# Cross-attention scores: sixteen 32x32 fp32 products a batch for twelve block-diagonal products of split operands

### What is the reference?

```python
def _L0_xattn_ref(query, key, value, mask, Wq, bq, Wk, bk, Wv, bv, Wo, bo):
    q = _split_heads(query @ Wq + bq)
    k = _split_heads(key @ Wk + bk)
    v = _split_heads(value @ Wv + bv)
    scores = jnp.einsum('bhqd,bhkd->bhqk', q, k) / math.sqrt(DK)
    scores = jnp.where(mask[:, None, :, :] == 0, jnp.float32(-1000000000.0), scores)
    p = jax.nn.softmax(scores, axis=-1)
    x = jnp.einsum('bhqk,bhkd->bhqd', p, v)
    x = x.transpose(0, 2, 1, 3).reshape(query.shape[0], -1, D)
    return x @ Wo + bo
...
x = x + _L0_xattn_ref(_layernorm(x), ctx_1024, ctx_1024, mask_BxSxS2_ik0, ...)
x = x + _L0_attn_ref(_layernorm(x), L0_attn_Wqkv, L0_attn_Wout)
x = x + _L0_ffn_ref(_layernorm(x), ...)
```

### Which lines change?

A batch's scores become sixteen products, one a head: the 32 rows of the head in Q as they lie are the weights (32x32), the 32 rows of K are streamed (257 columns), both plain fp32. The head's place in the rows of the array is j, its place in the columns is g, and the four j write four different PSUM banks. All sixteen of a batch follow one projection block, and the waits for them stand ahead of that block's last product. K is evacuated once, by ScalarE. The expansion on GpSimd and the low parts of Q and K are gone. The products with V go to two of the scores' banks.

```diff
-def product3(eng, out, w_hi, w_lo, m_hi, m_lo):
+def product3(eng, out, w_hi, w_lo, m_hi, m_lo, before_last=None):
 
     last = None
     for c in range(C):
         for k, (w, m) in enumerate(((w_hi, m_hi), (w_hi, m_lo), (w_lo, m_hi))):
+            if before_last is not None and c == C - 1 and k == 2:
+                before_last()
             last = eng.matmul(out, w(c), m(c), start=(c == 0 and k == 0), stop=(c == C - 1 and k == 2))
     return last
...
-        kt_hi = sb("kt_hi", [P, 2, C, 2, KEYS + 1], F32R)
-        kt_lo = sb("kt_lo", [P, 2, C, 2, KEYS + 1], F32R)
+        kt = sb("kt", [P, 2, C, 2, KEYS])
         v = w["v"]
         mask_raw = sb("mask_raw", [P, 2, KEYS], I32)
         mask = sb("mask", [P, 2, 2, KEYS])
         qt = sb("qt", [P, 2, C, 64])
-        qb_hi = sb("qb_hi", [P, 2, C, P], F32R)
-        qb_lo = sb("qb_lo", [P, 2, C, P], F32R)
...
-        PROJ, SC, PT, OUT = (0, 1), (2, 3, 4), (5, 6), 7
+        PROJ, SC, PT = (0, 1), (2, 3, 4, 5), (6, 7)
+        VALUES, OUT = (SC[0], SC[2]), SC[1]
...
-        SCORES_AFTER = ((0, (0, 1)), (0, (2, 3)), (1, (0, 1)), (1, (2, 3)))
-
-        def bank(g, h, par):
-
-
-            return SC[(h * C + g + (2 if par else 0)) % 3]
+        SCORES_AFTER = {0: 0, 2: 1}
+        ROWS_AFTER = ((0, (0, 1)), (0, (2, 3)), (1, (0, 1)), (1, (2, 3)))
...
-                wait(sp, qb_ready, (p - 1) * 8)
+                wait(sp, sc_mm, (p - 1) * 8)
...
-        @block.gpsimd
-        def _(pool):
-            def expand(p, par, h, nth):
-                if h == 0:
-                    pool.wait_ge(q_in[par], nth * 16)
-                wait(pool, sc_mm, (p * 2 + (h - 1)) * 4)
-                for j in range(HG):
-                    r = slice(j * DK, (j + 1) * DK)
-                    pool.tensor_tensor(qb_hi[r, h, :, r], qt[r, par, :, h * S:(h + 1) * S],
-                                       one[r].unsqueeze(1).to_broadcast([DK, C, S]), ALU.mult).then_inc(qb_hi_done, 1)
-                for j in range(HG):
-                    r = slice(j * DK, (j + 1) * DK)
-                    pool.wait_ge(qb_hi_done, (p * 2 + h) * 4 + (j + 1))
-                    pool.tensor_tensor(qb_lo[r, h, :, r], qt[r, par, :, h * S:(h + 1) * S],
-                                       qb_hi[r, h, :, r].bitcast(F32), ALU.subtract).then_inc(qb_ready, 1)
...
-                        act.activation(kt_hi[:, par, n, :, 0:NK], ps[:, PROJ[n % 2], :].rearrange(
-                            "p (h k) -> p h k", h=2), ACT.Identity, bias=w["bk"][:, n:n + 1]).then_inc(k_hi_done, 1)
+                        act.activation(kt[:, par, n, :, 0:NK], ps[:, PROJ[n % 2], :].rearrange(
+                            "p (h k) -> p h k", h=2), ACT.Identity, bias=w["bk"][:, n:n + 1]).then_inc(k_done, 1)
...
-                        dve.tensor_tensor_reduce(sm[:, h, g, :], ps[:, bank(g, h, par), 0:KEYS],
+                        dve.tensor_tensor_reduce(sm[:, h, g, :], ps[:, SC[g], 0:KEYS],
...
-                def k_low(n):
-
-                    if not project:
-                        return
-                    dve.wait_ge(k_hi_done, p * 4 + (n + 1))
-                    dve.scalar_tensor_tensor(kt_lo[:, par, n, :, 0:NK], ps[:, PROJ[n % 2], :].rearrange(
-                        "p (h k) -> p h k", h=2), w["bk"][:, n:n + 1], kt_hi[:, par, n, :, 0:NK].bitcast(F32),
-                        ALU.add, ALU.subtract).then_inc(k_done, 1)
...
-                    dve.tensor_tensor(ot[:, :, at:at + S], ps[:, OUT, 0:P].rearrange("p (g q) -> p g q", g=C),
+                    dve.tensor_tensor(ot[:, :, at:at + S], ps[:, VALUES[h], 0:P].rearrange("p (g q) -> p g q", g=C),
...
-                    k_low(n)
-                    mask_rows(*SCORES_AFTER[n])
+                    mask_rows(*ROWS_AFTER[n])
...
+                    ready = (lambda: scores_ready(SCORES_AFTER[n])) if attend and n in SCORES_AFTER else None
                     if not project:
...
+                                     lambda c: cx_hi[:, par, c, :], lambda c: cx_lo[:, par, c, :],
+                                     before_last=ready)
...
-                def scores(h, groups):
+                def scores_ready(h):
+
+                    b = (p - 1) * 2 + h
+                    if h == 0:
+                        pe.wait_ge(q_in[1 - par], q_count())
+                        pe.wait_ge(k_done, p * 4)
+                        wait(pe, o_done, b)
+                        if par == 1:
+                            wait(pe, x2_done, p // 2 if isinstance(p, int) else loop[0])
+                    wait(pe, masked, b * 4)
+
+                def scores(h):
                     if not attend:
                         return
-                    b = (p - 1) * 2 + h
-                    if groups[0] == 0:
-                        pe.wait_ge(qb_ready, b * 4 + 4)
-                        if h == 0:
-                            pe.wait_ge(k_done, p * 4)
-                    for g in groups:
-
-                        first = par == 0 and h == 0 and g == 0
-                        wait(pe, masked, b * 4 if first else b * 4 + (g - 2))
-                        out = ps[:, bank(g, h, par), 0:KEYS + 1]
-                        k_hi, k_lo = kt_hi[:, 1 - par, g, h, :], kt_lo[:, 1 - par, g, h, :]
-                        pe.matmul(out, qb_hi[:, h, g, :], k_hi, start=True, stop=False)
-                        pe.matmul(out, qb_hi[:, h, g, :], k_lo, start=False, stop=False)
-                        pe.matmul(out, qb_lo[:, h, g, :], k_hi, start=False, stop=True).then_inc(sc_mm, 1)
+                    for j in range(HG):
+                        r = slice(j * DK, (j + 1) * DK)
+                        for g in range(C):
+                            i = pe.matmul(ps[g * S:(g + 1) * S, SC[j], 0:KEYS], qt[r, 1 - par, g, h * S:(h + 1) * S],
+                                          kt[r, 1 - par, g, h, :], start=True, stop=True)
+                        i.then_inc(sc_mm, 1)
...
-                    wait(pe, o_done, b)
-                    if par == 1 and h == 0:
-
-                        wait(pe, x2_done, p // 2 if isinstance(p, int) else loop[0])
+                    pe.wait_ge(masked, p * 8)
                     for g in range(C):
                         for kc in range(2):
                             for j in range(HG):
                                 f = g * P + j * DK
-                                i = pe.matmul(ps[j * DK:(j + 1) * DK, OUT, g * S:(g + 1) * S],
+                                i = pe.matmul(ps[j * DK:(j + 1) * DK, VALUES[h], g * S:(g + 1) * S],
                                               v[:, 1 - par, 2 * h + kc, f:f + DK],
-                                              pt[:, h, kc, f:f + DK], start=(kc == 0), stop=(kc == 1))
+                                              pt[:, h, kc, j * P + g * S:j * P + (g + 1) * S],
+                                              start=(kc == 0), stop=(kc == 1))
...
-                    scores(*SCORES_AFTER[n])
+                    if n in SCORES_AFTER:
+                        scores(SCORES_AFTER[n])
...
```

More of the change, by code:

```diff
@@ L453, in phase_b @@
         gate = sb("gates", [1, 2 * C])
-        one = sb("one", [P, 1])
         ps = ctx.enter_context(nc.psum_tensor("b_ps", [P, 8, 512], F32))
-        PROJ, SC, PT, OUT = (0, 1), (2, 3, 4), (5, 6), 7
+        PROJ, SC, PT = (0, 1), (2, 3, 4, 5), (6, 7)
+        VALUES, OUT = (SC[0], SC[2]), SC[1]
         q_in = [sem("q_in0"), sem("q_in1")]
         mask_in, x_in, bo_in = sem("mask_in"), sem("x_in"), sem("bo_in")
-        zeroed, bk_ready = sem("zeroed"), sem("bk_ready")
-        qb_hi_done = sem("qb_hi_done")
-        mask_ready, qb_ready = sem("mask_ready"), sem("qb_ready")
+        bk_ready, mask_ready = sem("bk_ready"), sem("mask_ready")
         ctx_in, cx_done = w["ctx_in"], w["cx_done"]
         proj_mm = sem("proj_mm")
-        k_hi_done, k_done, v_done = sem("k_hi_done"), sem("k_done"), sem("v_done")
+        k_done, v_done = sem("k_done"), sem("v_done")
         sc_mm, masked, exp_done = sem("sc_mm"), sem("masked"), sem("exp_done")
@@ L615, in step @@
                     evac(n)
-                    exps(*SCORES_AFTER[n])
+                    exps(*ROWS_AFTER[n])
                 pt_out(0)
@@ L738, in step @@
                     quad_out()
-            bk_cols = w["bk"][:].unsqueeze(2).unsqueeze(3).to_broadcast([P, C, 2, 2])
             for par in range(2):
[L742 to L746, removed]
+                dve.tensor_copy(kt[:, par, :, :, NK:],
+                                w["bk"][:].unsqueeze(2).unsqueeze(3).to_broadcast([P, C, 2, 1])).then_inc(bk_ready, 1)
             dve.wait_ge(bo_in, 16)
@@ L762, in project_block @@
                 def project_block(n):
+                    ready = (lambda: scores_ready(SCORES_AFTER[n])) if attend and n in SCORES_AFTER else None
                     if not project:
+                        if ready is not None:
+                            ready()
                         return
@@ L777, in project_block @@
```

(12 more changed lines are left out.)

### What does the profiler show before the change?

One profiled execution on the slowest core, in us unless ns is written; L12 is line 12 of the kernel. 1 busy time (PEld: TensorE's weight loads), 2 busy tenths in 40 slices (PEclk: granted clock), 3 DMA queues, 4 the chain that ended last, 5 costly groups with the idle time before them and its releaser, 6 DMA issues. The chain is left out here.

```text
span 2721.9 us, 62171 instructions
## 1 busy us (share of the span) xinstructions
PE 2635.6 (97%) x23072; PEld 2161.8 (79%) x23072; DVE 1522.3 (56%) x4741; ACT 1056.4 (39%) x2326; POOL 615.4 (23%) x1138
## 2 busy tenths in 40 slices
PE   6999999999999999999999999999998899999998
PEld 5888888888888888888888888888886777777776
DVE  8546555655555556555555554555555565545545
ACT  3333333333333333334333333343335443443442
POOL 2022222222222222222222222222222221212222
PEclk9999999999999999999999999999998999999999
DMA  5421121111111211211112111111122011110101
GB/s 189 144 89 52 50 71 55 50 66 55 55 50 50 73 53 50 66 59 51 50 50 75 51 50 66 60 50 50 54 70 101 17 48 47 46 46 7 39 31 47
DMA packets 80058, 162.33 MB, mean 60 GB/s; under 512 B 9476, under 2 KB 25860, under 8 KB 80004
## 3 DMA queue, kind: packets, MB, share of 16 engines
q1 hardware_dynamic: 80004, 161.59, 17.8%
HBM read 136.39 MB, written 25.17 MB: 59 GB/s over the span
## 5 line engine op out<-in xcount | busy, mean ns | idle before, releaser
L549 POOL TENSOR_TENSOR b_qb_hi<-b_qt,b_one 32x128 fp32r<-32x128 f32 x512 | 209.9, 410 | 1427.1 <-PE b_ps L801 1392.0
L673 DVE SCALAR_TENSOR_TENSOR b_kt_lo<-b_ps,bk,b_kt_hi 128x512 fp32r<-128x512 f32 x256 | 192.5, 752 | 578.1 <-ACT b_kt_hi L584 572.7
L62 PE MATMUL b_ps<-wv_hi,split_hi 128*128 128x512 f32 x1024 | 428.4, 418 | 0.0
L62 PE MATMUL b_ps<-split_hi,wk_hi 128*128 128x512 f32 x1024 | 404.6, 395 | 3.3 <-PEq L151 1.7
L62 PE MATMUL b_ps<-wv_hi,split_lo 128*128 128x512 f32 x1024 | 405.2, 396 | 0.0
L62 PE MATMUL b_ps<-wv_lo,split_hi 128*128 128x512 f32 x1024 | 404.5, 395 | 0.0
L62 PE MATMUL b_ps<-split_lo,wk_hi 128*128 128x512 f32 x1024 | 404.1, 395 | 0.0
L62 PE MATMUL b_ps<-split_hi,wk_lo 128*128 128x512 f32 x1024 | 403.9, 394 | 0.0
L601 ACT ACTIVATE b_pr<-b_sm,b_low 128x257 f32<-128x257 f32 x512 | 257.8, 505 | 295.9 <-DVE b_low L664 295.9
L591 ACT COPY v<-b_ps 128x512 f32<-128x512 f32 x256 | 150.3, 587 | 563.0 <-PE b_ps L62 563.0
L584 ACT ACTIVATE b_kt_hi<-b_ps,bk 128x512 fp32r<-128x512 f32 x256 | 176.5, 690 | 342.1 <-PE b_ps L62 342.1
(11 more groups left out here) (177 smaller groups left out, 4526.6 us busy)
## 6 DMA issues: line engine op xcount, KB each, us to landing
raw<-ctx_dram SPq DMA_DIRECT2D x128, 514.0 KB, 4.1
b_mask_raw<-mask_dram SPq DMA_DIRECT2D x256, 64.2 KB, 1.8
raw<-x_scratch SPq DMA_DIRECT2D x16, 1024.0 KB, 5.8
a_x<-x_dram SPq DMA_DIRECT2D x8, 1024.0 KB, 5.1
q_scratch<-v SPq DMA_DIRECT2D x8, 1024.0 KB, 4.4
b_qt<-q_scratch SPq DMA_DIRECT2D x64, 128.0 KB, 2.1
b_x<-x_dram SPq DMA_DIRECT2D x32, 256.0 KB, 2.7
x_scratch<-row SPq DMA_DIRECT2D x32, 256.0 KB, 2.0
```

Of the source, the lines that this page charges most:

```text
L62: last = eng.matmul(out, w(c), m(c), start=(c == 0 and k == 0), stop=(c == C - 1 and k == 2))
L549: pool.tensor_tensor(qb_hi[r, h, :, r], qt[r, par, :, h * S:(h + 1) * S], one[r].unsqueeze(1).to_broadcast([DK, C, S]), ALU.mult).then_inc ...
L673: dve.scalar_tensor_tensor(kt_lo[:, par, n, :, 0:NK], ps[:, PROJ[n % 2], :].rearrange("p (h k) -> p h k", h=2), w["bk"][:, n:n + 1], kt_hi ...
```

### How fast was the old version?

| | us |
|---|---|
| measured time, median of 3 | 2723.32 (2722.46 to 2723.76) |
| span of the profiled execution | 2721.9 |
| TensorE busy | 2635.6 (97%), 23072 products |
| VectorE busy | 1522.3 (56%) |
| ScalarE busy | 1056.4 (39%) |
| GpSimd busy | 615.4 (23%) |
| idle of GpSimd ahead of the Q expansion, line 549 | 1427.1 |
| busy of the second evacuation of K on VectorE, line 673, 256 times | 192.5 (752 ns each) |
| busy of the first evacuation of K on ScalarE, line 584, 256 times | 176.5 (690 ns each) |

### Faster or slower?

New time over old: 0.9721, so faster.

The changed kernel takes 2648.01 us (median of 4, 2646.36 to 2648.91) where the kernel before takes 2722.89 us in the same set of runs: a ratio of 0.9721, 95% interval 0.9708 to 0.9735, or 75 us less. The profiled execution has a span of 2646.4 us.

What follows compares the result with a forecast made beforehand. TensorE was taken to bound the cross-attention: 0.8 us of new score products for 1.46 us removed, 0.66 x 128 = 85 us less, 2723 to 2638 us. The stated forecast was 2642 us, range 2605 to 2735 us.

Steps and rivals of the forecast that it cites:

- TensorE's queue sets the time of the cross-attention: Cross-attention: TensorE's products stand back to back, so what its queue does per batch moves the end; 85 us less.
- The removed products cost 1.46 us a batch: Cross-attention scores: twelve full-array products start 0.12 us apart, 1.46 us removed 128 times, 187 us in all.
- Sixteen tiles run together and cost 0.8 us a batch: New score products: about 0.44 us streaming, 0.15 us stagger, and about 0.1 us each to leave and return to full-array products.
- four row groups run together: New score products: row groups with their own banks overlap like column tiles, so sixteen need about 0.44 us; held likely.
- The feared way to a slower kernel: Scores: row groups do not overlap in two-pass fp32, sixteen take 1.95 us, about 2786 us; chance of slower 0.18.
- The sum: Cross-attention: 0.8 us replaces 1.46 us a batch, 0.66 x 128 = 85 us less, 2723 to 2638 us.
- The helpers are worth nothing: GpSimd's Q expansions and VectorE's second K evacuation disappear, but TensorE hardly waits for them, so they get nothing.
- the scores stand between the same K blocks as before: Order of TensorE's work in cross-attention: scores keep their place between K blocks, so nothing else should surface; no cost added.

### Why was the prediction right, and where it fell short?

**TensorE's queue sets the time of the cross-attention: right.** Its products stood back to back before and do so after the change, at the same granted clock (1.00 from 200 to 1200 us). The kernel went from 2722.89 to 2648.01 us, and 73.9 of the 75 us came between the first and the last product with V.

**The removed products cost 1.46 us a batch: right.** Twelve full-array products started 0.12 us apart, 187 us over 128 batches.

**Sixteen tiles run together and cost 0.8 us a batch: right, and it is the main cause.** The trace shows 0.85 us: 0.64 us for the set, where 0.59 us was put down, and 0.21 us to leave and return to full-array products. That four row groups run together was an assumption that no row then showed. With all sixteen products moved to one row group, and nothing else changed, the set took 1.87 us and the kernel 2800.37 us, so the assumption carries the whole gain. The Trainium skill ("TensorE: Matmul & The Clock Gate", Part 3 on row and column tiling) states that row and column tiling compose; the trace agrees, as sixteen first passes start within 0.10 us. It puts the issue overhead at about 4 ns a tile; here it was 7 ns between records, and the measurement decides. The feared way to a slower kernel, that two-pass fp32 products of different row groups would not overlap, which was put at about 2786 us, did not happen; the 2800.37 us show that its price was about right.

**The sum: the right terms, 10 us too large.** 85 us less were worked out, which gives 2638 us, and 75 us measured; the forecast of 2642 us stood 4 us above the sum, with no term for it. 0.05 us a batch more for the set is 6 us; about 2 us are given back in the last step of the phase, where no projection block hides the waits for VectorE; a remainder of some 2 us is not traced.

**The helpers are worth nothing: true of the old kernel, wrong of the new one.** The prediction gave nothing for the spreading of Q on GpSimd and the low part of K on VectorE, as TensorE hardly waited for them. In the kernel before that holds: without both it took 2723.28 us, ratio 0.9995. But with both put back beside the new products the kernel took 2728.90 us, all of the gain gone, and with the low part of K alone 2678.90 us.

The step that failed is the one that the scores stand between the same K blocks as before, so that nothing else surfaces. They do not. Before, six products stood behind each of the four K blocks, and now sixteen stand behind the first and sixteen behind the third. All scores of the second batch are thus ahead of the fourth K block, and the first transposes are due 3.55 us after these scores begin, where before it was 4.24 us. In that time VectorE has to mask and normalise. With the low part of K made ahead of the masks, the normalisation ended 3.65 us after the scores began in the old kernel, early enough, and ends after 3.60 us with the new products, 0.05 us too late. GpSimd's spreading of Q, which used to start 2.0 us after the normalisation had begun, starts 1.4 us ahead of it when it is put back beside the new products, and stretches it from 1.14 to 2.13 us. With both, TensorE waited 1.14 us a pair; with the low part of K alone, 0.19 us there and 0.23 us ahead of the first product with V, for ScalarE. That the new order is what makes the helpers dear is read from these times; no kernel with the sixteen products in the old order was run, and none with GpSimd's spreading alone.

That the time came out near the forecast is in this respect luck: the change drops the helpers together with the products, and the argument for leaving them out of the sum looked only at the old schedule. Of the two halves of the change the products make the gain, and dropping the helpers keeps it.

### What carries over to other kernels?

Where an operand has only 32 rows of contraction and 32 columns of output, plain fp32 products on sixteen tiles, each row group with a bank of its own, can be cheaper than split full-array products: 0.64 us for sixteen against 1.46 us for twelve here, plus about 0.2 us for the switch, which is paid once if all sixteen stand in one place. The gain hangs on the row groups: in one row group the sixteen took 1.87 us. "The engine never waits for it" holds for one schedule; when the critical engine becomes faster, look again at every helper whose slack was read from the old trace. A helper on GpSimd can cost through VectorE, with hardly a wait of TensorE for the helper itself: dropping GpSimd's work, with the low part of K kept, took the kernel from 2728.90 to 2678.90 us, of which at most 3 us lay in waits ahead of the scores.

### What did the runs show of the hardware?

- GpSimd's work nearly doubled the time of a VectorE instruction on SBUF. Four normalisations of 128x256 fp32 took 2.13 us while GpSimd spread Q and 1.14 us without it. In such a stretch the two engines went in step: three VectorE instructions started at 1018.88, 1019.41 and 1019.93 us, and GpSimd's within 0.01 us of each. In the kernel before the same thing fell on the split of the context, where nobody waited: 436 ns mean, against 352 ns in the changed kernel, which has no such work on GpSimd. The Trainium skill ("SBUF — State Buffer", section on SBUF's two separate sides) describes a port pair that VectorE and GpSimd lock in turn for a whole instruction; the traces agree in direction, as the slowing comes and goes with GpSimd's work, though no run here isolates the lock.
- A set of sixteen fp32 tile products of 257 columns, on four row groups and four column groups, started its first passes 7 ns apart and its second passes 0.24 us behind them. A second set on the same tiles started its records about 17 ns apart and cost 0.79 us in place of 0.64 us; ahead of a full set, a set of 32 columns still added 0.42 us a batch.
